# A state-space kernel on eight cores: the input-term products move from GpSimd to VectorE, and each block's stage gets a new order on VectorE, ScalarE and TensorE

## What was changed

The two products of the input term go from POOL to DVE, with two buffers for the kept row of B in place of one. On DVE the deltas now stand between the graph rows and the norms, and the products ahead of the scan. On ACT, softplus, the kept row of B and the decays of an earlier block stand ahead of silu, and `preT` is kept ahead of x_dbl. On PE, `cuts` changes, and `turn(b + 2)` stands ahead of `x_proj(b)` in every stage.

```diff
-        b0 = view(7696, BL)
+        b0_rows = (view(7696, BL), view(3600, BL))
@@ POOL
-            def make_du(b):
-                pool.wait_ge(delta_made, CI * (b + 1))
-                pool.wait_ge(u_made, CI * (b + 1))
-                pool.tensor_tensor(du(b), delta(b), u_buf[:, b % 2], ALU.mult).then_inc(du_made, 1)
-
-            def make_bu0(b):
-
-                pool.wait_ge(b0_kept, b + 1)
-                pool.wait_ge(du_made, b + 1)
-                if b:
-                    pool.wait_ge(scanned0, b)
-                pool.tensor_tensor(bu0, du(b), b0.unsqueeze(1).broadcast_to([P, CI, BL]), ALU.mult)\
-                    .then_inc(bu0_made, 1)
             for b in range(NB):
-                if b >= 2:
-                    make_du(b - 2)
-                    make_bu0(b - 2)
                 if b + 2 < len(UNITS):
                     root_of_unit(b + 2)
-            make_du(OWN - 1)
-            make_bu0(OWN - 1)
-            make_du(OWN)
             pool.wait_ge(gnn_done, NT)
+            pool.wait_ge(delta_made, CI * NB)
@@ PE
-                cuts = [at + 4, max(at + 13, due), max(at + 19, due), max(at + 24, due)]
+                cuts = [at + 3, max(at + 17, due), max(at + 19, due), max(at + 22, due)]
                 if b == OWN - 2:
                     cuts[3] = len(later)
...
                 gnn(cuts[0], cuts[1])
-                if b == OWN - 1:
+                if b < OWN:
                     turn(b + 2)
+                gnn(cuts[1], cuts[2])
                 x_proj(b)
                 if b == OWN - 1:
                     in_proj(OWN)
                     gate_proj()
-                gnn(cuts[1], cuts[2])
-                if b < OWN - 1:
-                    turn(b + 2)
                 gnn(cuts[2], cuts[3])
@@ ACT
             def keep_b0(b):
                 act.wait_ge(b0_done, b + 1)
-                if b:
-                    act.wait_ge(bu0_made, b)
-                act.activation(b0, ps[:, T_, 0:BL], ACT.Copy).then_inc(b0_kept, 1)
+                if b >= 2:
+                    act.wait_ge(bu0_made, b - 1)
+                act.activation(b0_rows[b % 2], ps[:, T_, 0:BL], ACT.Copy).then_inc(b0_kept, 1)
...
                 if b == OWN - 1:
                     keep_b0(b - 1)
                     keep_preT(b + 2)
+                if b:
+                    softplus(b - 1)
+                    if b != OWN - 1:
+                        keep_b0(b - 1)
+                if b >= 2:
+                    first_decay(b - 2)
                 for m in range(CI):
                     act.wait_ge(conv_done, CI * b + m + 1)
                     u = u_buf[:, b % 2, m, :]
                     act.activation(u, u, ACT.Silu, bias=vcol(V_CB + m)).then_inc(u_made, 1)
-                if b:
-                    softplus(b - 1)
+                if b < OWN - 1:
+                    keep_preT(b + 2)
                 act.wait_ge(xdbl_done, b + 1)
...
-                if b and b != OWN - 1:
-                    keep_b0(b - 1)
-                if b < OWN - 1:
-                    keep_preT(b + 2)
-                if b and b < OWN:
-                    first_decay(b - 1)
@@ DVE (make_du and make_bu0 as above, on dve, without the wait for u_made and for scanned0)
                 conv(b)
                 if b < OWN - 1:
                     graph_rows(b + 2)
-                    norms(b + 2)
-                if b == OWN:
-                    first_state(b - 2)
                 if b:
                     make_delta(b - 1)
-                if b >= 2 and b < OWN:
+                if b < OWN - 1:
+                    norms(b + 2)
+                if b:
+                    make_du(b - 1)
+                if b >= 2:
+                    make_bu0(b - 2)
                     first_state(b - 2)
                 split_dt(b)
...
             make_delta(OWN)
+            make_du(OWN)
...
+            make_bu0(OWN - 1)
             first_state(OWN - 1)
```

More of the change, by code:

```diff
@@ L1289, in make_delta, with make_du, make_bu0 @@
                         .then_inc(delta_made, 1)
+            def make_du(b):
+                dve.wait_ge(delta_made, CI * (b + 1))
+                dve.tensor_tensor(du(b), delta(b), u_buf[:, b % 2], ALU.mult).then_inc(du_made, 1)
+            def make_bu0(b):
+                dve.wait_ge(b0_kept, b + 1)
+                dve.wait_ge(du_made, b + 1)
+                dve.tensor_tensor(bu0, du(b), b0_rows[b % 2].unsqueeze(1).broadcast_to([P, CI, BL]), ALU.mult)\
+                    .then_inc(bu0_made, 1)
             def conv(b):
@@ L1415, in _ @@
             dve.wait_ge(b0_kept, NB)
-            dve.tensor_tensor(bu0, du(OWN), b0.unsqueeze(1).broadcast_to([P, CI, BL]), ALU.mult)\
+            dve.tensor_tensor(bu0, du(OWN), b0_rows[OWN % 2].unsqueeze(1).broadcast_to([P, CI, BL]), ALU.mult)\
                 .then_inc(bu0_made, 1)
```

## The computation

```python
# graph layer: x = x + relu(((D^-1/2 (adj + I) D^-1/2) @ layernorm(x)) @ W.T + b)
# then, on layernorm and rmsnorm of it, with 2048 rows, 256 features, 512 inner channels, 16 states:
xr = x @ W_in
xs, res = (xr[..., :D_IN], xr[..., D_IN:])
xc = causal_depthwise_conv(xs, conv_w, 4 taps) + conv_b
xs = silu(xc)
x_dbl = xs @ W_x
dt, Bm, Cm = x_dbl[..., :32], x_dbl[..., 32:48], x_dbl[..., 48:]
delta = softplus(dt @ W_dt + b_dt)
dA  = einsum('bld,dn->bldn', delta, A)
dBu = einsum('bld,bld,bln->bldn', delta, u, Bm)      # the "input term": delta * u * B
x = cumsum(dBu * dA_cs, axis=1) / (dA_cs + 1e-12)    # a scan over the rows
y = einsum('bldn,bln->bld', x, Cm) + u * Dp
out = (y * silu(res)) @ W_out                        # then a mixture of 8 experts on the core's own rows
```

## Baseline

| what | value |
|---|---|
| time, median of three runs | 365.72 us |
| the profiled execution's own time | 364.11 us |
| its span on the slowest core | 362.6 us |
| PE, DVE, ACT, POOL busy | 81%, 68%, 52%, 35% of the span |
| start of the convolution on DVE, blocks 0 to 7 | 106.44, 123.79, 141.35, 161.98, 182.60, 203.23, 229.02, 248.70 us |
| start of softplus of block 7 on ACT | 262.34 us |
| PE busy in 90 to 105, 120 to 135, 135 to 150 us | 15.00, 15.00, 14.90 of 15 us |
| PE busy in 165 to 180, 180 to 195, 195 to 210 us | 13.43, 11.84, 14.12 of 15 us |
| DVE busy in 120 to 135, 150 to 165, 195 to 210 us | 9.19, 13.13, 13.70 of 15 us |
| PE's granted clock in 225 to 240, 240 to 255, 255 to 270 us | 0.77, 0.74, 0.50 of full speed |

### One profiled run, no edit

The page is one execution under the profiler, slowest core; times in us unless marked ns, Lnnn a source line. Parts: engine busy times, 40 slices in busy tenths (PEclk is TensorE's granted clock), DMA queues, the critical chain, the costliest instruction groups (busy, mean ns, idle before and its releaser), DMA issues.

```text
span 362.6 us, 5415 instructions; the slowest of 8 cores (359.6 to 362.6 us)
## 1 busy us (share of the span) xinstructions
PE 293.5 (81%) x1504; PEld 252.8 (70%) x1504; DVE 247.5 (68%) x500; ACT 187.0 (52%) x345; POOL 128.1 (35%) x159
## 2 busy tenths in 40 slices
PE   0198996889998999989887979393525998899995
PEld 0187885668987888877776767272303887899995
DVE  1678899603437374797998978769499874287563
ACT  0476321111044477848385774547986181687450
POOL 1656677660101015151403224022258502955000
PEclk9999999999999999999999998696555999899999
DMA  7999999702001103020303021030000000000001
GB/s 175 208 348 350 334 347 336 278 0 94 24 2 50 71 5 118 18 104 0 120 1 121 0 82 40 0 119 2 5 0 2 1 1 0 2 3 0 2 3 33
DMA packets 6914, 30.78 MB, mean 85 GB/s; under 512 B 856, under 2 KB 1632, under 8 KB 4704
## 3 DMA queue, kind: packets, MB, share of 16 engines
q1 hardware_dynamic: 6448, 29.90, 24.5%
q10 hardware_dynamic: 432, 0.49, 1.0%
HBM read 29.86 MB, written 0.52 MB: 84 GB/s over the span
## 4 chain that ended last, share of the span: by engine, by line
PE 39%; DVE 21%; issue 11%; DMA 9%; SPq 9%; ACT 7%; POOL 3%; DVEq 1%; ACTq 0%; POOLq 0%
PE ps L64 13%; PE ps L650 12%; DMA arena<-adj_t 9%; PE ps L782 6%; SPq L442 5%; DVE shared L1320 5%; DVE shared L1302 5%; SPq L441 3%; PE ps L860 2%; PE ps L739 2%; DVE arena L1287 2%; POOL qr L526 2%; DVE xrow L1392 2%; ACT shared L1029 1%; DVE shared L1235 1%
## 5 line engine op out<-in xcount | busy, mean ns | idle before, releaser
L650 PE MATMUL ps<-zw,arena 128*128 128x256 f32 x512 | 120.6, 389 | 0.0
L650 PEld LDWEIGHTS ps<-zw,arena 128*128 128x128 f32 x512 | 98.0, 195 | 14.8 <-issue 1.7
L1302 DVE SCALAR_TENSOR_TENSOR shared<-shared,vec 128x256 f32<-128x256 f32 x96 | 38.8, 478 | 14.6 <-ACT shared L1070 14.5
L526 POOL TENSOR_TENSOR qr<-q,mhalf 128x4 f32<-128x4 f32 (+1 forms) x9 | 8.4, 937 | 86.4 <-DVE q L1265 86.4
L531 POOL TENSOR_TENSOR arena<-arena,shared 128x1024 f32<-128x1024 f32 x8 | 20.1, 2508 | 47.3 <-DVE arena L1287 47.3
L1235 DVE TENSOR_REDUCE shared<-arena 128x256 f32<-128x2048 f32 x8 | 29.7, 3711 | 5.3 <-DMA arena<-adj_t 5.3
L1320 DVE TENSOR_TENSOR_SCAN shared<-shared,carry 128x256 f32<-128x256 f32 x28 | 32.1, 1207 | 0.0
L64 PE MATMUL ps<-shared_parts,arena_parts 128*128 128x256 f32 x192 | 25.8, 294 | 0.9 <-DVE shared_parts L1496 0.9
L64 PEld LDWEIGHTS ps<-shared_parts,arena_parts 128*128 128x128 f32 x192 | 25.0, 203 | 0.9 <-issue 0.9
L739 PE MATMUL ps<-shared,win 128*128 128x256 f32 x112 | 25.3, 379 | 0.0
L64 PE MATMUL ps<-arena_parts,shared_parts 128*128 128x256 f32 x192 | 24.3, 283 | 0.0
(11 more groups left out here) (184 smaller groups left out, 525.7 us busy)
## 6 DMA issues: line engine op xcount, KB each, us to landing
arena<-adj_t SPq DMA_DIRECT2D x16, 1024.0 KB, 33.1
arena<-w SPq DMA_DIRECT2D x16, 512.0 KB, 4.1
xrow<-x SPq DMA_DIRECT2D x4, 512.0 KB, 10.2
win<-w_in SPq DMA_DIRECT2D x1, 1024.0 KB, 32.0
wout<-w_out SPq DMA_DIRECT2D x1, 512.0 KB, 27.2
shared<-gnn_wt ACTq DMA_DIRECT2D x1, 256.0 KB, 6.1
wx<-w_x SPq DMA_DIRECT2D x1, 256.0 KB, 29.6
shared<-w_dt SPq DMA_DIRECT2D x1, 256.0 KB, 27.9
```

Of the source, the lines that this page charges most:

```text
L526: pool.tensor_tensor(qr[:, 0:n], q[:, 0:n], mhalf[:, 0:n], ALU.pow).then_inc(rooted, 1)
L650: ins = pe.matmul(ps[:, GNN_BANK[k], i * D:(i + 1) * D], arena[t // TB][:, j, (t % TB) * P:(t % TB + 1) * P], zw[:, j, :], start=start, st ...
L1302: ins = dve.scalar_tensor_tensor(u, stage[:, i, j:j + BL], vcol(V_CW + TAPS * i + j), u, ALU.mult, ALU.add)
```

## Timing with the edit

Run time went up by 6.1%.

The changed kernel takes 387.58 us (median of 4 runs, 387.39 to 388.05) against 365.7 us: ratio 1.061, 95% interval 1.056 to 1.065. It is slower by 22 us. The profiled execution took 387.64 us, its slowest core spans 386.1 us against 362.6. In the experiments further down some cores ran at a lower clock than the others in nearly every execution, of the kernel before too, so "median span" is there the median of the spans of the other cores alone (360.9 and 361.4 us for the kernel before, 383.0 us for the changed kernel in its own runs), and stages are read on such a core.

The account below looks back on a forecast made before the run. Bound by PE to block 2, DVE in blocks 3 to 5, then turn's ring. Stages 0-1 +2.2 each, 2-4 -0.6 each, convolution 6 12-13 late, stage 6 -4.5, stage 7 +5.3, tail +1.4: +14, 379 us (369 to 387).

Parts of the forecast that it names:

- the ring over turn gets longer: Between convolutions: x_proj joins five graph products between turn and in_proj, so a stage lasts about 20 us, not DVE's 18.
- The deltas, priced at 0.4 us: On DVE, deltas now ahead of the norms: claimed to add 0.4 us to each stage of about 20 us.
- Those steps priced at TensorE's full clock: PE's steps around turn: x_proj taken at 1.89 us, a graph product at 0.46 us; PE idling before turn unpriced.
- Late graph products: convolution 6 later by 12 to 13 us: Stage 5: 39 instead of 29 graph products remain, so it takes 34 us instead of 25.8.
- VectorE gains 2 us a stage: DVE: four scans 2.68 for 4.72 us, split 2.53 us shortened, two products of about 1.4 us added; stage about 18.
- Stage 6 wins 4.5 us: Stage 6: 4.5 us shorter, since silu no longer waits behind the scan's decays.
- Stage 7 loses 5.3 us, through softplus ahead of silu: Stage 7: 5.3 us longer; softplus, row and decays now precede silu, x_proj and so softplus of block 7.
- The tail pays 1.4 us: After the last stage: about 1.4 us longer, for the product ahead of the scan.

## Looking back

### Why the prediction was wrong

The main cause of the 22 us is that TensorE runs out of graph products ahead of turn (its transposes of the norms), waits there 2.5 to 6.4 us in each stage, and then mostly does turn, x_proj and what stands between at half its clock. This is 12.8 of the 20.3 us by which stages 0 to 5 grew on the slowest core: with products that have no use put into those waits, and the useful work in its order, they took 130.1 in place of 142.9 us (122.6 before the change). The other 7.5 us are the graph products that were left for stages 4 and 5, at least 6.1, and the new order itself, at most 1.4. With two more useful graph products per stage put into the waits, clock and late products were mended together: 124.0 us. The rest of the 22 us is the last block's stage, 6.4 us, less 2.2 won in stage 6 and 1.0 at the end (the two profiled executions, from which these terms are, differ by 23.5 us).

The changed kernel shows the clock's part without any added product: behind the same wait of 3.78 us in stage 0 one core kept a granted clock of 1.00 and the stage took 19.1 us, and another had 0.72 and took 20.8. From core to core its stages 0 to 5 took 137.8 to 143.1 us; with the products in the waits they took 130.1 us on all eight.

- *Slower, since the ring over turn gets longer.* Right. The forecast said that a stage no longer closes on VectorE but over norms, turn, x_proj, five graph products and in_proj, about 20 us. With the clock held up stages 0 to 3 took 19.1 to 19.5 us; before the change 17.4 and 17.6 in stages 0 and 1 and 20.6 in 2 to 4. The deltas, priced at 0.4 us, cost nothing: in stage 1 turn began 11.3 us after the convolution, before the change 11.5.
- *Those steps priced at TensorE's full clock.* This is the step that failed. The forecast took x_proj at 1.89 us and a graph product at 0.46 us, and named TensorE's idle time ahead of turn without a price. On the slowest core, behind waits of 3.78, 2.51, 2.51, 2.86, 4.59 and 6.35 us, the granted clock fell, to 0.50 in the stretch after the wait of 2.86 us, and x_proj took 2.1 to 3.6 us. With the waits filled, stages 0 to 5 were 12.8 us shorter. The Trainium skill, "TensorE: Matmul & The Clock Gate", "Part 1: The HAM clock gate", says that the clock has two levels and that idleness brings the lower one; the trace agrees, with 0.50 and 1.00 in two neighbouring stretches.
- *Late graph products: convolution 6 later by 12 to 13 us.* It came 20.3 us later, and 7.5 us later with the clock held up, which is the clock that the forecast reckoned with. So its sum was about 5 us too long at that clock and hid part of the term that it left out. Stage 5 was forecast at 34 us and lasted 34.5, but 32.1 with the clock held up: that this number fits is in part luck. That the late products lengthen stages 4 and 5 is right: 21.2 and 32.1 us with the clock held up, 19.1 and 28.1 with two products more in each stage.
- *VectorE gains 2 us a stage.* Right for the engine: 16.1 us busy in place of 17.9, scans 2.68 for 4.72 us beside no GpSimd product. The Trainium skill, "SBUF — State Buffer", "Who interferes with whom", says that a VectorE instruction with two inputs in SBUF contends with a GpSimd one that reads there; the scans agree. It was worth nothing by itself: with the products moved alone the kernel took 1.0036 times as long as before (0.9992 to 1.0081), as ScalarE's decays still waited for the scan's end.
- *Stage 6 wins 4.5 us.* It won 2.2. x_proj and in_proj there took 3.75 and 4.81 us, where the full clock gives 1.89 and 3.62 (granted clock 0.61 in this stage). That this is what is missing is read from the rows; no run held the clock up there.
- *Stage 7 loses 5.3 us, through softplus ahead of silu.* It lost 6.4, and the cause was half seen. With softplus behind silu again and nothing else the stage took 21.7 us, no gain on 20.0, because the split of dt then waited for VectorE's scan. With VectorE's order undone in that block as well it took 15.7 us, for 13.6 before the change.
- *The tail pays 1.4 us.* Up to the experts it paid 0.5 (46.6 us from softplus of block 7 to their first product, for 46.1): two products of 1.23 and 1.39 us came in, and the scan of the delta sums took 3.51 us for 5.60 with no GpSimd product beside it. Then the first group of the experts' products took 5.98 us for 7.49, with a granted clock of 1.00 for 0.77 around it, and so the tail came out 1.0 us shorter. Three of the eight cores of the kernel before had 6.0 us there too, so no run shows that this is owed to the new order.

With the two repairs together (two products more per stage ahead of turn; the last block's order undone on both engines) the kernel takes 1.0062 times the time of before (1.0031 to 1.0094). By its stages it loses 5.0 us in stages 0 and 1 (20.8 and 19.1 us for 17.4 and 17.6; 1.7 of it is the clock in stage 0, which one core kept), 1.0 in stage 5 and 2.1 in stage 7, and wins 4.2 in stages 2 to 4 and 3.0 in stage 6: there the new orders do pay.

### What to carry to other kernels

Work that fills TensorE's waits is worth more than its own time: two graph products in the wait, 0.9 us, shortened a stage of 20.6 us by 1.5 us while doing more. When an order is changed so that TensorE waits, price the steps behind that wait at both levels of the clock, and look at more than one core: the same wait kept the clock on one and lost it on another. And when an engine is relieved, follow the ring that closes the stage first: here it ran over turn and in_proj, or over ScalarE's decays, and the relief on VectorE fell into its idle time. Where two engines' orders each hold a stage, undoing one shows nothing.

### What the runs showed of the hardware

- 45 products without use, in TensorE's waits, made the kernel 11.1 us shorter (median span of a core 371.9 for 383.0 us): the clock of the useful ones behind them was 1.00 throughout stages 0 to 5, where it averaged 0.85 to 0.92.
- The length of a wait did not settle alone whether the clock fell behind it. In one execution of the changed kernel, behind 3.78 us in stage 0 and 2.5 us in stage 2, one core took 19.1 us for each stage, and seven took 20.8 and 20.6 to 20.8. With 24 products per stage the waits of stages 1 to 4 were 1.6 to 2.0 us, and these stages took 19.1 to 19.5 us on all eight cores; behind the 4.59 and 6.3 us of the changed kernel's stages 4 and 5, turn ran at half rate (1.08 or 1.09 us for 0.63) on all eight. I had expected such short waits to cost their own length alone.
